# One constant of a graph layer: 3072 instead of 3328 nodes in the dense part, the two blocks between them served by gathers

## The chip, the core and the metric

The kernel runs on one core of a Trainium2 chip. The engines spoken of here are TensorE (PE; PEld is its weight load), VectorE (DVE), ScalarE (ACT), GpSimd (POOL) and SyncE (SP). The metric is the device time of one execution in microseconds (us), lower is better.

## The reference

One message-passing layer over a graph of 12,500 nodes, 200,000 edges sorted by destination, hidden size 128 and nine edge types:

```python
src_h = h[src] @ W_msg.T + b_msg
msg = src_h + edge_embed[edge_type]
messages = segment_sum(msg, dst, num_segments=12500)
h_new = gru_cell(messages, h, W_ih, W_hh, b_ih, b_hh)
out = layernorm(h + h_new)
```

Destinations are drawn as 12500 · u² with u uniform, so low node numbers receive many edges and high ones few. Of the 200,000 edges, 805.1 tiles of 128 have a destination below node 3328, and 773.1 tiles one below node 3072.

## The kernel before, in words

The kernel uses that a sum over edges of rows of x, and a count of the edge types, are all that the layer needs of the edges; the weights come afterwards. It forms these sums in two ways, and node `ND` is the border between them.

- **The dense part, nodes 0 to ND − 1.** For each run of edges that share a few destinations (a "slot" of up to 128 edges, 1684 of them in `DS`), DVE builds one-hot tables (item "B", lines 848, 851 and 854), PE multiplies them into a matrix of counts, node by source (line 1069), ACT copies it out of PSUM (line 1199), and PE multiplies the counts with all of x, which lies in SBUF as three bf16 parts (item "F", line 1083: 98 matmuls for each chunk of 128 nodes, `NQ` = 26 chunks). Items "S", "T" and "C" add up and turn a finished chunk. No row of x is fetched for an edge here.
- **The gathered part, nodes ND to 12,499.** The edges from tile `T0` on are taken 128 at a time. For each tile POOL issues one indirect DMA that fetches the 128 source rows into one of `RING` = 23 buffers (`gather`, line 590; the first 88 from x itself, the others from a copy in three bf16 parts, `x_split`). Four tiles are a group (item "G"): DVE makes one-hot tables from the destinations (lines 830 and 832), PE multiplies the gathered rows with them (line 1047 for the first 88 tiles, then line 1051; types in line 1056), and DVE adds the result to a ring of sums (item "GA", line 877). There are `NG` = 764 tiles and 191 groups. A gather waits until the buffer of 23 tiles earlier has been read; a group's matmuls wait for its four gathers.
- **The last stages.** Every block of 256 nodes (49 of them, dense ones among them) goes through the GRU and the layer norm (items "hh", "su", "rz" to "ln"; PE lines 1012, 1026 and 1029) and is stored by SP: one DMA for a gathered block, 16 small ones for a dense block (line 490). When a ring of 1024 nodes has been filled, item "wrap" folds its overflow back (DVE lines 881 and 883).

Ahead of all this the kernel looks up on the chip where each slot's edges begin: POOL issues 2 × `J` indirect DMAs, 14 of line 600 and 14 of line 606, in three pieces (the last of 6), each piece released by DVE after its passes of line 651 (one for each of the J columns). They stand in POOL's queue behind the first four gathers and ahead of the rest.

The function `schedule` writes one list of items, and PE, DVE and ACT each follow that list in its order; POOL simply issues all gathers one after another. `dense_units` spreads the dense items over the groups by their estimated cost, so that the dense part is finished a few groups before the last one:

```python
NQ = ND // FB                      # chunks of 128 nodes
CB0 = ND // BN                     # dense blocks of 256 nodes
T0 = int((E * math.sqrt(ND / N) - 3.5 * SPREAD) // (G * P)) * G
NG = TILES - T0                    # gathered tiles
SLOTS_N = len(DS)
J = -(-SLOTS_N // P)
while units and g >= LEAD and spent <= total * pace((g - LEAD) / (GROUPS - REST - LEAD)):
    w, u = units.pop(0)
    chunks.append([u])
```

The waits that POOL's queue holds are these:

```python
def gather(p, split, idx=idx):
    if p >= RING:
        pool.wait_ge(S["s_used"], p - RING + 1)
    pool.indirect_dma_start(...).then_inc(s_g[p % RING], 16)
```

Of the kernel before, what the change touches and what calls it, by code (L numbers as in the profile page):

```python
# [6 lines left out]
P = 128  # L7
G = 4
TILES = 1564
ND = 3328  # L10
BN = 256
FB = 128
RUN = 16
NQ = ND // FB
CB0 = ND // BN
MOST = 4
# [3 lines left out]
TAIL = N - (HI - 1) * P  # L20
SPREAD = math.sqrt(E * math.sqrt(ND / N) * (1 - math.sqrt(ND / N)))
T0 = int((E * math.sqrt(ND / N) - 3.5 * SPREAD) // (G * P)) * G
TC = int((E * math.sqrt(ND / N) + 4.5 * SPREAD) // P) + 2
NG = TILES - T0
# [76 lines left out]
def windows_of(run):  # L101
    out, n = [], run * RUN
    while n < (run + 1) * RUN:
        m = max([1] + [k for k in range(2, MOST + 1) if n % RUN + k <= RUN and tiles_for(n, k) == 1])
        out.append((n, m, tiles_for(n, m)))
        n += m
    return out


def even_blocks():  # L110
    work = {r: sum(t for _, _, t in windows_of(r)) for r in range(ND // RUN)}
    blocks = [[] for _ in range(NQ)]
    for r in sorted(work, key=lambda r: -work[r]):
        room = [b for b in blocks if len(b) < FB // RUN]
        min(room, key=lambda b: sum(work[k] for k in b)).append(r)
    blocks.sort(key=lambda b: sum(work[k] for k in b))
    return [r for b in blocks[:1] + blocks[:0:-1] for r in b]
# [1176 lines left out]
```

## Time and profile before

| | |
|---|---|
| three runs | 1032.72, 1033.65 and 1034.7 us, median 1033.65 us |
| the profiled execution's own time | 1031.83 us |
| its span, first to last instruction | 1029.7 us |
| mean granted clock of TensorE | 0.963 |
| PE, DVE, ACT, POOL busy | 92%, 81%, 62%, 74% of the span |
| DMA moved | 116.97 MB, 114 GB/s |

The span is cut into stages: up to about 70 us x is loaded and split and the slots are looked up, with TensorE working on the split; from about 70 to 120 us the first groups and slots run at a TensorE clock that is partly at half; from 120 to about 995 us groups, slots, F matmuls and last stages run mixed; from there to the end the last groups and blocks are finished. The profile's idle gap of an engine stands in square brackets behind an instruction, with what ended it; "issue" means that the profile shows no wait that ended it.

### The profile page before, as it was taken

To read this page: it belongs to the slowest core of one execution; us is meant where nothing else is said; L and a number is where in the kernel's file an instruction comes from. 1 tells how busy PE (TensorE), PEld (TensorE's weight loads), DVE (VectorE), ACT (ScalarE), POOL (GpSimd) and SP (SyncE) were. 2 spreads that over 40 slices of the span, in tenths; PEclk is the share of its full clock that TensorE was granted. 3 is DMA by queue.
4 is the path that set the end of the run, shared out by engine and by line. 5 is a ranking of instruction groups with operands and counts; after the bars stand their busy time and mean duration, and the time that the engine had idled before them with its cause. 6 is when DMAs were issued, how large, how long until landed. Compare 5 with 4: busy or idle time off the path is not lost.

```text
span 1029.7 us, 23001 instructions
## 1 busy us (share of the span) xinstructions
PE 947.6 (92%) x8241; PEld 627.0 (61%) x8241; DVE 839.1 (81%) x2672; ACT 636.0 (62%) x1215; POOL 760.6 (74%) x807
## 2 busy tenths in 40 slices
PE   5779899999999999999999999999999999899983
PEld 1247556666666666666666666666666666566652
DVE  8657688898888998888888888889887888798544
ACT  3674245667565866667667676667666766675532
POOL 7777777777777777777777777777777777777770
PEclk8985799999999999999999999999999999999996
DMA  8879223333333433333334334334343334343341
GB/s 258 236 221 345 53 65 91 96 96 96 95 104 86 105 101 106 100 95 100 105 97 109 93 97 106 100 94 112 93 112 94 105 100 112 94 112 98 107 120 35
DMA packets 95666, 116.97 MB, mean 114 GB/s; under 512 B 20028, under 2 KB 81272, under 8 KB 95545
## 3 DMA queue, kind: packets, MB, share of 16 engines
q0 software_dynamic: 36608, 75.94, 27.9%
q1 hardware_dynamic: 57080, 37.80, 12.5%
q10 hardware_dynamic: 1856, 1.68, 0.5%
q8 instruction: 68, 1.11, 0.4%
q14 instruction: 54, 0.43, 0.1%
HBM read 99.34 MB, written 16.00 MB: 112 GB/s over the span
## 4 chain that ended last, share of the span: by engine, by line
PE 75%; DVE 12%; ACT 5%; issue 4%; DMA 3%; SPq 1%; DVEq 0%; ACTq 0%
PE psf L1083 33%; PE psb L1069 13%; PE pAB L1012 6%; PE pAB L1026 6%; PE psg L1051 5%; DMA arena<-in_x 3%; PE psg L1047 3%; DVE ohk L848 2%; PE psg L1056 2%; PE pAB L1029 2%; DVE ohl L854 2%; ACT mem L1199 1%; DVE ohk L851 1%; PE psf L1088 1%; PE pAB L956 1%
## 5 line engine op out<-in xcount | busy, mean ns | idle before, releaser
L590 POOL DMA_INDIRECT xg<-x_split,idx x676 | 642.6, 951 | 206.0 <-issue 179.5
L1083 PE MATMUL psf<-mem 128*128 128x384 bf16 x2548 | 563.1, 327 | 6.1 <-ACT arena L1209 5.3
L1199 ACT CAST mem<-psb 128x432 f16<-128x432 f32 x832 | 403.7, 521 | 225.4 <-PE psb L1069 222.8
L1069 PE MATMUL psb<-ohk,ohl 128*128 128x108 bf16 (+3 forms) x1801 | 387.7, 259 | 20.2 <-DVE ohl L854 12.9
L848 DVE TENSOR_TENSOR ohk<-table_bank,prm 128x392 bf16<-128x392 f16 (+3 forms) x421 | 259.9, 617 | 34.2 <-PE psb L1069 32.8
L1083 PEld LDWEIGHTS psf<-mem 128*128 128x128 f16 x2548 | 219.0, 98 | 105.3 <-issue 17.5
L1069 PEld LDWEIGHTS psb<-ohk,ohl 128*128 128x128 bf16 x1801 | 166.3, 99 | 144.7 <-DVE ohl L854 22.5
L854 DVE TENSOR_TENSOR ohl<-table_bank,prm 128x512 bf16<-128x512 f16 x421 | 173.9, 413 | 0.0
L590 POOL DMA_INDIRECT xg<-in_x,idx x88 | 84.8, 963 | 26.9 <-issue 19.8
L851 DVE TENSOR_TENSOR ohk<-table_bank,sort 128x40 bf16<-128x40 f16 (+3 forms) x421 | 102.3, 243 | 0.0
L1051 PE MATMUL psg<-ohs,xg 128*128 128x56 bf16 (+9 forms) x2028 | 94.8, 195 | 2.9 <-issue 2.9
L877 DVE TENSOR_TENSOR mem<-mem,psg 128x120 f32 (+10 forms) x191 | 55.9, 293 | 50.9 <-PE psg L1056 42.8
L1051 PEld LDWEIGHTS psg<-ohs,xg 128*128 128x128 bf16 x2028 | 85.7, 97 | 17.3 <-issue 3.5
L830 DVE TENSOR_TENSOR ohs<-rel,table_bank 128x240 f32<-128x240 f16 (+10 forms) x191 | 83.3, 436 | 0.8 <-DVE flag L738 0.8
L1012 PE MATMUL pAB<-whh,xb 128*128 128x384 f32 x188 | 69.4, 492 | 0.0
L1176 ACT ACTIVATE arena<-pAB 128x512 f32<-128x512 f32 x47 | 28.1, 597 | 60.2 <-PE pAB L1029 60.1
L1176 ACT ACT_TABLE_LOAD x48 | 61.6, 1283 | 0.9
L1184 ACT ACT_TABLE_LOAD x48 | 61.6, 1283 | 0.9
L1056 PE MATMUL psg<-ohs,tohb 128*128 128x60 bf16 (+10 forms) x764 | 56.8, 197 | 0.0
L1026 PE MATMUL pAB<-wihc,mem 128*128 128x384 f32 x140 | 51.8, 493 | 0.6 <-DVE cnts L770 0.6
L784 DVE TENSOR_TENSOR arena<-pAB,arena 128x256 f32<-128x256 f32 x47 | 19.8, 421 | 36.7 <-ACT arena L1176 36.5
L1029 PE MATMUL pAB<-emw,cnts 128*128 128x512 f32 x94 | 43.4, 543 | 0.0
(148 smaller groups left out, 803.3 us busy)
## 6 DMA issues: line engine op xcount, KB each, us to landing
xg<-x_split,idx POOLq DMA_INDIRECT x676
x_split<-mem SPq DMA_DIRECT2D x24, 384.0 KB
xb<-in_xT SPq DMA_DIRECT2D x49, 128.0 KB
arena<-in_x SPq DMA_DIRECT2D x24, 256.0 KB, 7.3
arena<-in_xN SPq DMA_DIRECT2D x47, 128.0 KB
out<-arena SPq DMA_DIRECT2D x18, 128.0 KB
out<-spill SPq DMA_DIRECT2D x17, 128.0 KB
out<-spill SPq DMA_DIRECT2D x112, 8.0 KB
```

The lines of the kernel that those rows point to most:

```text
L590: pool.indirect_dma_start(out=xg[:, p % RING, :] if split else xg32(p % RING), out_offset=None, in_=x_d if split else x, in_offset=bass.In ...
L830: v.tensor_tensor(onehots(g)[0], rel[:, g, :].unsqueeze(2).to_broadcast([P, G, w]), count_up[:, 0:w].unsqueeze(1).to_broadcast([P, G, w]), ...
L848: v.tensor_tensor(nodes[:, :, :, HT:HC], numbers[:, :, HT:HC].unsqueeze(1).to_broadcast([P, k, m, HI]), key[:, a:a + k, :].unsqueeze(2).to ...
L851: v.tensor_tensor(nodes[:, :, :, 0:HT], numbers[:, :, HT:2 * HT].unsqueeze(1).to_broadcast([P, k, m, HT]), sort[:, a:a + k].unsqueeze(2).u ...
L854: v.tensor_tensor(ohl[:, a % KB:a % KB + k, :].rearrange("p k (c t) -> p k c t", t=2), count_up[:, 0:P].rearrange("p (c t) -> p c t", t=2) ...
L1012: ins = pe.matmul(pAB[:, s, H:4 * H], xb[:, i % 2, s * P:(s + 1) * P], whh[:, :], start=True, stop=False, skip_group_check=True)
L1026: pe.matmul(pAB[:, s, 0:3 * H], sums[:, s * P:(s + 1) * P], wihc[:, :], start=False, stop=False, skip_group_check=True)
L1051: ins = pe.matmul(g2[:, 0, 0:w], xg[:, p % RING, c * H:(c + 1) * H], oh16[:, j, :], start=(j == 0 and c == 0), stop=(j == G - 1 and c == 2 ...
L1069: ins = pe.matmul(psb[:, bank % NB, held * HC:(held + m) * HC], ohl[:, e % KB, :], ohk[:, e % KB, d * HC:(d + m) * HC], start=(k == 0), st ...
L1083: pe.matmul(psf[:, 0:3 * H], Bb[q % 2][0:kk, HT + h, :], xs[0:kk, h, :, :].rearrange("p c f -> p (c f)"), start=(h == 0), stop=(h == HI - ...
L1176: act.activation(rz[:, :, :], pAB[:, :, H:3 * H], ACT.Sigmoid).then_inc(S["s_rz"], 1)
L1199: act.copy(Bb[q % 2][:, :, n:n + MOST], psb[:, bank % NB, 0:MOST * HC].rearrange("p (d h) -> p h d", h=HC)).then_inc(S["s_eb"], 1)
```

## The change

One constant changes. Everything that is worked out from it changes with it.

```diff
-ND = 3328
+ND = 3072
```

| worked out from it | before | now |
|---|---|---|
| dense chunks NQ, dense blocks CB0 | 26, 13 | 24, 12 |
| first gathered tile T0 | 800 | 768 |
| gathers NG, groups | 764, 191 | 796, 199 |
| slots, columns J | 1684, 14 | 1620, 13 |
| matmuls of line 1069, of line 1083 | 1801, 2548 | 1737, 2352 |
| evictions of line 1199 | 832 | 768 |
| "zero" and "wrap" items | 35, 8 | 36, 9 |
| elements of a pass of line 651 | 816 | 784 |

In POOL's queue, early in the program, `prm<-in_dstB` is line 600, `mem<-in_rec` line 606 and `xg<-x_split` the gathers of the main part:

```order
 L590 DMA xg<-in_x,idx 128x128 x4
-L600 DMA prm<-in_dstB,ohl 128x128 x14
-L606 DMA mem<-in_rec,ohl 128x384 x14
+L600 DMA prm<-in_dstB,ohl 128x128 x13
+L606 DMA mem<-in_rec,ohl 128x384 x13
 L590 DMA xg<-in_x,idx 128x128 x84
 L479 TENSOR_LOAD flag
 L613 COMPARE_AND_BRANCH
-L590 DMA xg<-x_split,idx 128x384 x676
+L590 DMA xg<-x_split,idx 128x384 x708
```

Two look-up DMAs are gone and 32 gathers are added at the end of the row; nothing else in POOL's queue moves.

On PE, shortly before the end of the dense part, before (`psf<-mem` are F matmuls, `psg<-ohs,xg` a group's matmuls with the gathered rows, `pAB<-whh,xb` a block's last stages):

```order
L1083 MATMUL psf<-mem 128x384 x20
L1051 MATMUL psg<-ohs,xg 128x88 x12
L1056 MATMUL psg<-ohs,tohb 128x88 x4
L1083 MATMUL psf<-mem 128x384 x22
L1051 MATMUL psg<-ohs,xg 128x88 x12
L1056 MATMUL psg<-ohs,tohb 128x88 x4
L1083 MATMUL psf<-mem 128x384 x16
L1012 MATMUL pAB<-whh,xb 128x384 x2
L1083 MATMUL psf<-mem 128x384 x6
L1088 MATMUL psf<-mem,sel 128x128 x9
```

and at the same place now:

```order
L1083 MATMUL psf<-mem 128x384 x18
L1051 MATMUL psg<-ohs,xg 128x88 x12
L1056 MATMUL psg<-ohs,tohb 128x88 x4
L1083 MATMUL psf<-mem 128x384 x20
L1051 MATMUL psg<-ohs,xg 128x88 x12
L1056 MATMUL psg<-ohs,tohb 128x88 x4
L1083 MATMUL psf<-mem 128x384 x14
L1012 MATMUL pAB<-whh,xb 128x384 x2
L1083 MATMUL psf<-mem 128x384 x6
L1088 MATMUL psf<-mem,sel 128x128 x9
```

Each group has two F matmuls fewer between it and the next. From there to the last matmul the two lists agree row for row: three more groups, the last two of them among the last stages of the last blocks.

On DVE, after the last but one group (`mem<-mem,psg` is the add of a group's sums, `arena<-mem` the norm of a dense block, `cnts<-mem` the counts for the last block), from the list of now against that of before:

```order
 L809 RECIPROCAL mem<-mem 128x2
 L811 TENSOR_SCALAR arena<-mem 128x128 x2
+L881 TENSOR_TENSOR mem<-mem 128x2x96
+L883 MEMSET mem 128x2x96
 L799 BN_STATS st<-arena 128x6 x2
 L802 BN_AGGR mv<-st 128x2 x2
```

The ninth "wrap" stands there, ahead of the add of the last group.

## Rows read from the trace of the kernel before

**Rows 1.** The page, span and busy time of each engine with its instructions.

```profile
span 1029.7 us, 23001 instructions
PE 947.6 (92%) x8241; PEld 627.0 (61%) x8241; DVE 839.1 (81%) x2672; ACT 636.0 (62%) x1215; POOL 760.6 (74%) x807
```

**Rows 2.** The page, chain that ended last, shares of the span by engine.

```profile
PE 75%; DVE 12%; ACT 5%; issue 4%; DMA 3%; SPq 1%; DVEq 0%; ACTq 0%
```

**Rows 3.** Waits of POOL: who, for what, total us, times, longest us.

```profile
POOL xg L590 <- issue: 199.3, 654, 0.3
POOL xg L590 <- PE psg L1051: 25.9, 85, 0.3
```

**Rows 4.** Line 590: duration ns min/median/max, first and last start in us.

```profile
L590 POOL DMA_INDIRECT xg<-x_split,idx x676: 942/946/1187, 156.1 to 1003.4; - x169
L590 POOL DMA_INDIRECT xg<-in_x,idx x88: 940/944/1467, 6.8 to 154.8; - x88
```

**Rows 5.** Stretches from the start, line 590: busy us (instructions begun), clock, DMA share, GB/s.

```profile
0.00:500.00 500.00, 345.21 (x363) 0.95 0.46 128
...
0.00:900.00 900.00, 648.29 (x681) 0.97 0.42 116
```

**Rows 6.** The same two stretches, matmuls of line 1051 (three for each tile).

```profile
0.00:500.00 500.00, 33.86 (x804) 0.95 0.46 128
...
0.00:900.00 900.00, 80.17 (x1756) 0.97 0.42 116
```

**Rows 7.** POOL in order of time: start us, us, instruction, idle before it.

```profile
20.70 0.94 POOL L600 DMA_INDIRECT prm<-in_dstB,ohl  x1 [0.30 <-issue]
23.35 0.94 POOL L600 DMA_INDIRECT prm<-in_dstB,ohl  x1 [1.71 <-DVE ohl L655]
...
74.82 0.94 POOL L590 DMA_INDIRECT xg<-in_x,idx  x1 [0.30 <-PE psg L1047]
...
993.42 0.95 POOL L590 DMA_INDIRECT xg<-x_split,idx  x1 [0.30 <-issue]
...
1003.43 0.94 POOL L590 DMA_INDIRECT xg<-x_split,idx  x1 [0.30 <-issue]
```

**Rows 8.** DVE in order of time, the last pass of line 651.

```profile
21.60 1.06 DVE L651 TENSOR_SCALAR_CACHE_REDUCE ohk<-mem,ohl 128x816 bf16<-128x816 int32 x1
```

**Rows 9.** PE in order of time: the first group, the third from the end.

```profile
69.89 1.40 PE L1047 MATMUL psg<-ohs,xg 128*128 128x48 f32 x8 [1.20 <-issue]
...
998.03 0.64 PE L1051 MATMUL psg<-ohs,xg 128*128 128x88 bf16 x12 [2.86 <-issue]
```

**Rows 10.** Groups of instructions: count, busy us, mean ns of one, idle before.

```profile
L1083 PE MATMUL psf<-mem 128*128 128x384 bf16 x2548 | 563.1, 327 | 6.1 <-ACT arena L1209 5.3 <-ACT mem L1199 0.6
...
L1069 PE MATMUL psb<-ohk,ohl 128*128 128x108 bf16 (+3 forms) x1801 | 387.7, 259 | 20.2 <-DVE ohl L854 12.9 <-ACT mem L1199 6.8
...
L1051 PE MATMUL psg<-ohs,xg 128*128 128x56 bf16 (+9 forms) x2028 | 94.8, 195 | 2.9 <-issue 2.9
...
L1056 PE MATMUL psg<-ohs,tohb 128*128 128x60 bf16 (+10 forms) x764 | 56.8, 197 | 0.0
...
L881 DVE TENSOR_TENSOR mem<-mem 128x192 f32<-128x192 f32 x8 | 2.8, 352 | 0.0
...
L883 DVE MEMSET mem<- 128x192 f32 x8 | 1.7, 218 | 0.9
```

**Rows 11.** The end, DVE and SP's queue in order of time.

```profile
1013.01 9.24 SPq L490 DMA_DIRECT2D out<-arena  x16
...
1023.36 0.17 DVE L809 RECIPROCAL mem<-mem 128x2 f32<-128x2 f32 x1 [0.85 <-DMA out<-arena]
```

**Rows 12.** Stretches, all engines: length, PE, PEld, DVE, ACT, POOL busy; clock, DMA, GB/s.

```profile
300.00:500.00 200.00, 193.72 (x1846) 129.27 (x1845) 175.49 (x569) 133.54 (x261) 151.57 (x160) 1.00 0.38 99
...
900.00:995.00 95.00, 91.71 (x811) 62.09 (x807) 67.85 (x214) 52.53 (x96) 71.85 (x77) 1.00 0.40 108
...
70.50:111.40 40.90, 37.61 (x215) 28.39 (x213) 25.20 (x84) 17.12 (x37) 30.84 (x34) 0.50 0.86 282
```

## The prediction

> **What bounds the kernel now.** I read the page's engine table first. PE is busy 92% of the span and POOL 74% [rows 1], and the chain that ended last runs through PE for 75% and does not name POOL at all [rows 2]. Read so, PE is the bound, and a change that takes matmuls away and gives POOL work looks like a gain. The next views say otherwise.
>
> The waits of POOL come second. Its gathers show an idle gap before each of them, 654 put down to "issue" and 85 to PE, but in both rows the longest is 0.3 us [rows 3], and single rows show 0.30 us before a gather whether PE or "issue" is named [rows 7]. That is the pause between any two of these instructions, not a wait that something ended. POOL's 74% is therefore full: 0.946 us of each gather (the median) and 0.30 us of pause make 1.25 us, and nothing else fits in. The line's own view confirms it over the whole run: 676 gathers of the split kind start between 156.1 and 1003.4 us, 847.3 / 675 = 1.255 us apart, and the smallest takes 942 ns, the median 946 [rows 4]. The period does not ease with load: POOL is busy 151.57 us of 200 in the middle, where DVE is busy 175 us (88%), and 71.85 of 95 (the same 76%) near the end, where DVE is at 71% [rows 12]. So from 6.8 to 1003.4 us POOL issues one indirect DMA behind the other, 764 + 28 = 792 of them, with one real gap (below).
>
> Third, is POOL ever held, or PE ever starved? At 500 us 363 gathers have begun, and PE has begun 804 / 3 = 268 tiles of line 1051 after the 88 of line 1047, so 356; at 900 us 681 against 1756 / 3 + 88 = 673 [rows 5, 6]. POOL is 7 to 8 tiles ahead, far from the 23 at which the ring would hold it, and PE is a few microseconds behind the data. The two are in balance: PE has work for about 97% of the time that POOL gives it (193.72 us of 200) [rows 12].
>
> Last, who sets the end? The third group from the end waits 2.86 us and starts at 998.03 us [rows 9]; its last gather is the ninth from the end and starts at 993.42 us, 4.6 us earlier [rows 7]. With no other event named, that idle time is PE waiting for rows. The last gather starts at 1003.43 us, and the span ends 26.3 us later [rows 1, 7]. The length is POOL's queue plus a fixed tail.
>
> **The change part by part.**
>
> Added on POOL: 32 gathers of the split kind. At 1.255 us each that is 40.2 us. The shortest makes 0.942 + 0.30 = 1.242, and the stretch from 500 to 900 us 400 / (681 − 363) = 1.258 us [rows 4, 5]; so 39.7 to 40.3.
>
> Removed on POOL: one DMA of line 600 and one of line 606. A row of line 600 is 0.94 + 0.30 us [rows 7]; two are 2.5 us less.
>
> The one real gap: the ninth look-up DMA starts 23.35 us after 1.71 us of idleness, ended by DVE's line 655 [rows 7]. It waits for the third piece of the look-up, six columns before and five now. One pass of line 651 takes 1.06 us [rows 8], so DVE is ready 1.1 us earlier, and 13 passes over 784 instead of 816 elements give up to 4% of 13.8 us, 0.5 us, on top. The gap above the usual 0.30 us is 1.41 us; I take 1.3 away, with 1.1 and 1.4 as ends.
>
> Does POOL then run into the ring? The first gather that needs a buffer back is the 24th, at 74.82 us [rows 7]. Now it comes 3.8 us earlier, at 71.0. The first group's matmuls start at 69.89 us and take 1.40 us for four tiles [rows 9], so the first tile is read by about 70.3 us: just clear. If it isn't, up to 1 us of the saving is lost.
>
> Taken from PE: 196 matmuls of line 1083 (mean of the busy time 563.1 / 2548 = 0.221 us, 43.3 us) and 64 of line 1069 (387.7 / 1801 = 0.215, 13.8 us), against 32 tiles more of lines 1051 (3 × 94.8 / 2028 = 0.140) and 1056 (0.074), 6.9 us [rows 10]. About 50 us less. DVE and ACT lose work too. All of it is worth nothing here: PE is behind POOL in the order of the data, so it will wait longer for rows. This is the step on which the sign rests.
>
> The tail: PE's list is the same from the third group from the end on, and that group is already released by its gathers. So the 26.3 us stay. One thing is new in it, a "wrap" on DVE ahead of the last group's add, 0.352 + 0.218 us [rows 10]. What is late there is the row of 16 stores on SP, started at 1013.01 us before the wrap's place; DVE waits 0.85 us for their landing at the end [rows 11]. That covers most of the wrap; its cost lies between 0 and 0.6 us, and I take 0.2. (The block with the 16 stores stands at the same place from the end as before.)
>
> Sum: 40.2 − 2.5 − 1.3 + 0.2 = +36.6 us. On the profiled execution's own 1031.83 us (span 1029.7 and 2.1 around it) that is 1068.4 us. The median of the runs shown, 1033.65, lies 1.8 us above that execution, so the median forecast is 1070.2 us. Ends of the terms: 39.7 − 2.5 − 1.4 = +35.8, and 40.3 − 2.5 − 1.1 + 1.0 (the ring) + 0.6 = +38.3.
>
> A rule to weigh against this: the Trainium skill, "SBUF — State Buffer", section "SBUF: two separate sides", says that certain VectorE instructions lock GpSimd out of a port that it needs to write the descriptors of its DMAs, so that such a DMA seems blocked by VectorE. By it, less one-hot work on DVE would make gathers quicker. The equal busy share of POOL beside DVE at 88% and at 71% [rows 12] speaks against it.
>
> **The rivals.**
>
> *PE is the bound, and the time falls.* For it: 92% busy, 75% of the chain [rows 1, 2]. Then 50 us of matmuls less would give 1031.8 − 50 = 982 us, 984 by the median. It decides only if POOL's queue can be passed in that time: 822 DMAs from 6.8 us with the tail of 26.3 and 2.1 around leave (1031.8 − 6.8 − 26.3 − 2.1) / 822 = 1.213 us for each just to equal the time before, and the shortest in the trace needs 1.242. Against it stand also the 0.3 us gaps [rows 3].
>
> *PE falls behind, and it gets slower still.* When PE waits for rows in each group, its clock may drop. In the trace, the granted clock is at half from 70.5 to 111.4 us, behind a stretch with pauses [rows 9, 12], and PE does 37.61 us of work there that takes half at the full level: 19 us lost. POOL is then held once PE is 23 tiles behind; it has 15 tiles, 15 × 1.255 = 19 us, in hand. One such drop is just absorbed; two in a row cost about 19 us, 1089 us. For it: PE's share falls from 97% of the some 880 us between 120 and 1000 us to (0.97 × 880 − 50) / (880 + 37) = 88%. Against: the gaps are a fraction of a microsecond in each 5 us group, and the clock reads 1.00 throughout the stretch from 300 to 995 us [rows 12], where PE had pauses too. The Trainium skill, "TensorE: Matmul & The Clock Gate", section "HAM oscillation — how this bites in real kernels", tells of a kernel whose matmuls start at half the clock after every wait for data; by that this rival would be the rule, and the granted clock of the main stretch will tell.
>
> *Gathers get quicker with a quieter DVE.* If every gather fell from 1.255 to the 1.242 of the shortest, 822 × 0.013 = 11 us come back: 1059 us. Against it is the equal share above.
>
> That the kernel takes its slow branch instead can be left out: 773.1 tiles of edges lie below node 3072, between tile 768, where the gathers start, and the last one looked up at 784.
>
> **How the numbers follow.** Forecast 0.88; PE as the bound 0.04; PE falling behind 0.05; quicker gathers 0.03. The forecast's own range is 1068 to 1073 us, from the ends of its terms and a microsecond of scatter between runs. To leave a tail that is released somewhat differently inside, I state 1064 to 1077. A measurement of this kernel tells about 0.2%, 2 us, from no change. Faster is the first rival's 0.04, no change 0.01 for a mixture of it, slower 0.95.
>
> **What would show it.** POOL at 76% of every stretch with 1.25 us a gather, 708 of them of the split kind, the last one starting near 1040 us, and the end 26 us behind it. The gap at 23 us nearly gone. PE busy about 900 us in a longer span, with more idle time ahead of line 1051 put down to "issue", and fewer than 7 tiles behind POOL. The granted clock at 1.00 in the main stretch. The forecast is wrong if POOL's gaps grow past 0.3 us, if a gather's period changes, or if the span ends less than 20 or more than 30 us after the last gather's start.

## The result and the profile after

The changed kernel takes 1067.64 us (median of 8 runs, 1065.79 to 1071.37), the kernel before 1034.55 us beside it. The ratio is 1.0326, with a 95% interval of 1.0312 to 1.0340: slower by 33 us. The forecast was 1070.2 us, 35.6 above the median of 1034.55 or 36.6 on the profiled execution's own time. The measured median lies inside the stated 1064 to 1077, but just below the 1068 to 1073 that the ends of the terms had given. The profiled execution went from 1031.83 to 1066.45 us, +34.6, and its span from 1029.7 to 1064.6 us, +34.9.

The page's engine table and the chain that ended last, of the changed kernel (against [rows 1, 2]):

```profile
span 1064.6 us, 22616 instructions
PE 927.4 (87%) x8084; PEld 612.7 (58%) x8084; DVE 817.7 (77%) x2646; ACT 604.3 (57%) x1147; POOL 790.0 (74%) x837
...
PE 50%; POOL 17%; DMA 14%; issue 8%; DVE 7%; ACT 3%; DVEq 0%; SPq 0%; POOLq 0%; ACTq 0%
```

Every computing engine has less to do in a longer span, except POOL: 30 us more busy time and the same 74% of the span. In the chain PE fell from 75% to 50%, and POOL and the DMAs, nearly absent before, have 31%. POOL's share did not change when it became visible as the bound; it was full at 74% all along.

Line 590 in the changed kernel (duration in ns, first and last start in us), against [rows 4]:

```profile
L590 POOL DMA_INDIRECT xg<-x_split,idx x708: 942/946/1180, 152.2 to 1040.8; - x177
```

708 gathers of the same median, (1040.8 − 152.2) / 707 = 1.257 us apart. The waits of POOL, and what PE waits for before the gathered groups (who, for what, total us, times, longest us), against [rows 3]:

```profile
POOL xg L590 <- issue: 206.3, 677, 0.3
...
PE psg L1051 <- DMA xg<-x_split,idx: 52.7, 67, 3.2
...
POOL xg L590 <- PE psg L1051: 28.6, 94, 0.3
```

POOL still has no gap over 0.3 us in the main part. The second row is new: PE now stands idle for 52.7 us before groups whose rows have not landed; before, the same matmuls were preceded by 2.9 us of idle time [rows 10]. How far POOL is ahead shows in the gathers and the matmuls of line 1051 begun by 900 us, one row each, against [rows 5, 6]:

```profile
0.00:900.00 900.00, 651.30 (x684) 0.96 0.42 115
```

```profile
0.00:900.00 900.00, 93.52 (x1776) 0.96 0.42 115
```

684 against 1776 / 3 + 88 = 680 tiles: 4 tiles, where it was 8. Measured group by group, from the start of a group's last gather to its last tile on PE, the median over the main part fell from 7.2 to 3.7 us; the smallest is 2.6 us, and that is a gather's way from POOL to PE. The TensorE work that the change took away has become waiting: PE's idle time grew by 55 us, 35 from the longer span and 20 from less busy time.

### The profile page after: what moved, and what is told of

It reads as the page before. It is cut to its first block, busy times and chain, and to the rows that moved or that the text cites. A ratio compares the mean times of both kernels' runs of the same rounds, so it can differ in the third digit from the quotient of the medians.

```text
span 1064.6 us, 22616 instructions
## 1 busy us (share of the span) xinstructions
PE 927.4 (87%) x8084; PEld 612.7 (58%) x8084; DVE 817.7 (77%) x2646; ACT 604.3 (57%) x1147; POOL 790.0 (74%) x837
## 4 chain that ended last, share of the span: by engine, by line
PE 50%; POOL 17%; DMA 14%; issue 8%; DVE 7%; ACT 3%; DVEq 0%; SPq 0%; POOLq 0%; ACTq 0%
PE psf L1083 19%; POOL xg L590 17%; DMA xg<-x_split,idx 11%; PE psb L1069 8%; PE pAB L1012 4%; PE psg L1051 4%; PE pAB L1026 4%; DMA arena<-in_x 3%; PE psg L1047 3%; PE psg L1056 1%; PE pAB L1029 1%; PE pAB L956 1%; DVE ohl L854 1%; DVE ohk L848 1%; PE psf L1088 1%
## 5 line engine op out<-in xcount | busy, mean ns | idle before, releaser
L590 POOL DMA_INDIRECT xg<-x_split,idx x708 | 674.1, 952 | 215.7 <-issue 186.5
L1083 PE MATMUL psf<-mem 128*128 128x384 bf16 (+1 forms) x2352 | 522.4, 328 | 2.8 <-ACT arena L1209 2.6
L1199 ACT CAST mem<-psb 128x432 f16<-128x432 f32 x768 | 372.2, 521 | 252.7 <-PE psb L1069 248.8
L1069 PE MATMUL psb<-ohk,ohl 128*128 128x108 bf16 (+3 forms) x1737 | 359.8, 256 | 18.3 <-DVE ohl L854 10.6
L1083 PEld LDWEIGHTS psf<-mem 128*128 128x128 f16 (+1 forms) x2352 | 201.5, 98 | 88.7 <-issue 16.3
L1051 PE MATMUL psg<-ohs,xg 128*128 128x60 bf16 (+9 forms) x2124 | 114.7, 197 | 56.5 <-DMA xg<-x_split,idx 52.7
L877 DVE TENSOR_TENSOR mem<-mem,psg 128x112 f32 (+10 forms) x199 | 58.4, 293 | 109.4 <-PE psg L1056 104.6
L830 DVE TENSOR_TENSOR ohs<-rel,table_bank 128x224 f32<-128x224 f16 (+10 forms) x199 | 86.2, 433 | 0.8 <-DVE flag L738 0.8
L1056 PE MATMUL psg<-ohs,tohb 128*128 128x52 bf16 (+10 forms) x796 | 59.6, 197 | 0.0
L832 DVE TENSOR_TENSOR tohb<-typ,table_bank 128x72 bf16<-128x72 f16 x199 | 44.3, 222 | 0.0
```

Source lines behind the costliest of these rows:

```text
L590: pool.indirect_dma_start(out=xg[:, p % RING, :] if split else xg32(p % RING), out_offset=None, in_=x_d if split else x, in_offset=bass.In ...
L830: v.tensor_tensor(onehots(g)[0], rel[:, g, :].unsqueeze(2).to_broadcast([P, G, w]), count_up[:, 0:w].unsqueeze(1).to_broadcast([P, G, w]), ...
L1051: ins = pe.matmul(g2[:, 0, 0:w], xg[:, p % RING, c * H:(c + 1) * H], oh16[:, j, :], start=(j == 0 and c == 0), stop=(j == G - 1 and c == 2 ...
L1069: ins = pe.matmul(psb[:, bank % NB, held * HC:(held + m) * HC], ohl[:, e % KB, :], ohk[:, e % KB, d * HC:(d + m) * HC], start=(k == 0), st ...
L1083: pe.matmul(psf[:, 0:3 * H], Bb[q % 2][0:kk, HT + h, :], xs[0:kk, h, :, :].rearrange("p c f -> p (c f)"), start=(h == 0), stop=(h == HI - ...
L1199: act.copy(Bb[q % 2][:, :, n:n + MOST], psb[:, bank % NB, 0:MOST * HC].rearrange("p (d h) -> p h d", h=HC)).then_inc(S["s_eb"], 1)
```

## Where the 35 us of the profiled execution come from

POOL in order of time, changed kernel (start us, us, instruction, idle before it), against [rows 7]:

```profile
20.90 0.94 POOL L600 DMA_INDIRECT prm<-in_dstB,ohl  x1 [0.30 <-issue]
22.14 0.94 POOL L600 DMA_INDIRECT prm<-in_dstB,ohl  x1 [0.30 <-issue]
...
70.56 1.14 POOL L590 DMA_INDIRECT xg<-in_x,idx  x1 [0.35 <-PE psg L1047]
...
1030.75 0.95 POOL L590 DMA_INDIRECT xg<-x_split,idx  x1 [0.30 <-issue]
...
1040.76 0.95 POOL L590 DMA_INDIRECT xg<-x_split,idx  x1 [0.30 <-issue]
```

The real gap near 23 us is gone, all 1.41 us of it. The 24th gather starts at 70.56 us instead of 74.82, 4.3 us earlier, and its buffer is just free (0.35 us of idleness instead of 0.30). The last gather starts at 1040.76 instead of 1003.43 us, +37.3: 32 × 1.257 = 40.2, less 2.5 for two look-ups and 1.4 for the gap, makes 36.3, and the rest is a period that is 1.6 ns longer over some 700 gathers. From there to the end it is 23.9 us, where it was 26.3: −2.4. Together +34.9.

The tail is what the prediction had as fixed. PE at the third group from the end, changed kernel (start us, us, instruction, idle before it), against [rows 9]:

```profile
1032.48 0.76 PE L1051 MATMUL psg<-ohs,xg 128*128 128x88 bf16 x9 [2.87 <-DVE mem L877]
1033.44 0.40 PE L1051 MATMUL psg<-ohs,xg 128*128 128x88 bf16 x3 [0.21 <-DMA xg<-x_split,idx]
```

Here the idle time has a name: VectorE's add of the group before, at line 877; only the group's last tile waits for its rows. In the kernel before the page wrote "issue" for the same 2.86 us. That add stands in its DVE timeline:

```profile
997.60 0.33 DVE L877 TENSOR_TENSOR mem<-mem,psg 128x176 f32 x1
```

It ends at 997.93 us, and the group starts at 998.03 [rows 9]. So this group was released by DVE before, too, 4.6 us after its last gather had started, and is now released by its gather after 2.7 us. From that group on, the time to the end is 31.7 us before, and 31.2 now from the tile that waited for rows. That half microsecond is no finding: from the start of this group to the end it is between 30.0 and 33.3 us in the seven profiles here of kernels whose lists agree from there on, the wrap aside. So of the 2.4 us, 1.9 are the earlier release.

The clock of TensorE in three stretches of the changed kernel's main part (length; PE, PEld, DVE, ACT, POOL busy; clock, DMA share, GB/s):

```profile
560.00:575.00 15.00, 13.07 (x120) 9.22 (x119) 11.56 (x44) 9.50 (x18) 11.36 (x12) 0.89 0.40 107
755.00:770.00 15.00, 13.19 (x114) 8.78 (x113) 11.36 (x40) 9.17 (x19) 11.35 (x13) 0.89 0.40 107
840.00:860.00 20.00, 15.95 (x122) 10.46 (x122) 12.61 (x41) 8.74 (x17) 15.16 (x16) 0.83 0.39 106
```

A mean of 0.89 over 15 us is about 3.3 us at the lower of the two levels (1.2 instead of 2.4 GHz), 0.83 over 20 us is 6.8 us. It fell three times, for some 13 us in all, where the kernel before stayed at 1.00 in the same part [rows 12]. These are PE's longest waits in the three stretches, each just ahead of a fall or at its start:

```profile
567.86 0.49 PE L1094 MATMUL psf<-ident,added 128*128 128x128 f32 x2 [1.84 <-DVE added L889]
...
761.56 0.49 PE L1094 MATMUL psf<-ident,added 128*128 128x128 f32 x2 [1.78 <-DVE added L889]
...
849.08 0.38 PE L1051 MATMUL psg<-ohs,xg 128*128 128x80 bf16 x3 [3.23 <-DMA xg<-x_split,idx]
```

Only the last is a wait for gathered rows; the other two are waits for VectorE's sum of a chunk. The kernel before had waits of the second kind, up to 1.8 us, with no fall, so what sets off a fall is not shown. POOL's share of these stretches is 76% as everywhere, so they cost nothing.

## The experiments

**32 gathers less, all matmuls kept.** The count that a tile waits for is lowered to match.

```diff
+LEFT_OUT = set(range(121, 121 + 32 * 20, 20))
 for p in range(SWITCH * G, NG):
-    gather(p, True)
+    if p not in LEFT_OUT:
+        gather(p, True)
```

> The changed kernel without 32 of its gathers, spread evenly over the main part; for these tiles TensorE multiplies the rows that an earlier gather left in the buffer, so all matmuls, their order and all one-hot work stay. POOL's queue sets the time: 32 x 1.257 us = 40 us less, 1026 to 1029 us. TensorE's order of work, its pacing or its clock sets the time: no change, 1066 to 1069 us.

Measured: 1028.3 us, against 1033.8 us of the kernel before in the same runs, ratio 0.9941 (0.9920 to 0.9962). Line 590 (here 594), same view as above:

```profile
L594 POOL DMA_INDIRECT xg<-x_split,idx x676: 942/946/1196, 153.3 to 1001.2; - x169
```

The last gather starts 39.6 us earlier than in the changed kernel, and the median falls by 39.3 us. PE's list is that of the changed kernel and its mean clock is no higher (0.955, against 0.959), so that list can be worked off in 1028 us: neither its order nor its pacing nor its clock is what made the 33 us. The span of the profiled execution falls by 36.8 us, as its end comes 26.6 us after the last gather, where it was 23.9. This kernel has as many gathers as the one before and is 5.5 us faster by the medians. Two look-ups and the gap are worth 3.9 us; the rest is not explained, as the lag at the end is not shorter here (26.6 and 26.3 us).

**The other half alone: less work for PE in the kernel before.**

```diff
 for h in range(HI * f // PARTS, HI * (f + 1) // PARTS):
+    if 40 <= h < 48:
+        continue
```

> The kernel before without 8 of the 98 F matmuls of each chunk of 128 nodes (208 in all, about as much TensorE work as the change takes away); nothing else changes. POOL's queue sets the time: the last gather starts where it did, near 1003 us, and only the lag of TensorE and VectorE behind POOL at the end goes, 2 to 3 us, so 1031 to 1033 us. TensorE sets the time: 208 x 0.163 to 0.221 = 34 to 46 us less, 988 to 1000 us.

Measured: 1032.86 us, ratio 0.9998 (0.9987 to 1.0010): no change. Line 590, and the engine table, of this kernel:

```profile
L590 POOL DMA_INDIRECT xg<-x_split,idx x676: 942/946/1192, 155.6 to 1003.4; - x169
```

```profile
PE 924.0 (90%) x8033; PEld 607.3 (59%) x8033; DVE 839.4 (81%) x2672; ACT 633.7 (61%) x1215; POOL 760.5 (74%) x807
```

208 matmuls and 24 us of busy time are gone from the engine that has 92% of the page, and the last gather starts in the same 0.1 us. The 2 to 3 us that the first theory gave at the end did not come either. In this profile PE now waited for rows a little:

```profile
PE psg L1051 <- DMA xg<-x_split,idx: 8.3, 9, 2.3
```

Its lag behind the gathers, from the start of a group's last gather to its last tile, came down to 2.7 us, but between about 647 and 677 us, where the clock was low for 3.4 us, it grew to 8.3 us (in the kernel before from 4.0 to 6.7). The third group from the end then started 4.2 us after its last gather, where it was 4.6 before.

**PE's work put back in the changed kernel.**

```diff
-for h in hs:
+for h in [h for h in hs for _ in range(2 if 40 <= h < 48 else 1)]:
```

> The changed kernel with 8 of the 98 F matmuls of each chunk issued twice (192 in all, which puts back about what the change takes from TensorE); nothing else changes. POOL's queue sets the time: 1066 to 1071 us, with TensorE's waits for gathered rows (53 us before lines 1051 in the changed kernel) down to under 20 us and at most 2 to 3 us more at the end. TensorE sets the time: 31 to 42 us more, 1099 to 1110 us.

Measured: 1065.46 us, ratio to the kernel before 1.0306 (1.0286 to 1.0326), an interval that overlaps the changed kernel's. PE's wait for rows, in the view of the waits, fell, but only to

```profile
PE psg L1051 <- DMA xg<-x_split,idx: 29.0, 38, 2.3
```

so 192 matmuls more took 24 us of the 53 us of waiting, and 29 us are left.

**The border one block the other way.**

```diff
-ND = 3328
+ND = 3584
```

> The border one block further the other way, 3584 nodes in the dense part: 28 gathers fewer than with 3328, 196 F matmuls and 64 slot matmuls more. POOL's queue alone sets the time: 28 x 1.255 = 35 us less than before, 997 to 1000 us. The later of the two queues sets it: POOL would be done by 968 us, but TensorE, which had 97% of its time filled before, gets about 50 us more work, so 1065 to 1085 us and POOL held by the ring, with gaps over 0.3 us before its gathers.

Measured: 1081.29 us, ratio 1.0459 (1.0440 to 1.0478). Fewer gathers, and 47 us slower. The row of POOL's waits that shows why:

```profile
POOL xg L590 <- PE psg L1051: 97.5, 110, 3.6
```

Waits for PE of up to 3.6 us ahead of a gather, where no other kernel here has more than 0.5: POOL is held by the ring. By 500 us it has begun 343 gathers, and PE has begun 696 matmuls of line 1051 (stretches from the start, line 590 and line 1051, columns as in [rows 5]):

```profile
0.00:500.00 500.00, 326.15 (x343) 0.96 0.44 123
```

```profile
0.00:500.00 500.00, 29.43 (x696) 0.96 0.44 123
```

The matmuls are 232 + 88 = 320 tiles, 23 behind, all that the ring holds. Here the consumer's side is the bound; that it is PE's own work is shown by the last run. Of the three borders tried, 3328 is the one at which the two queues are about equal, and each side is steep.

**64 rows in a gather instead of 128.**

```diff
+k = P // 2 if split and p >= SWITCH * G + RING else P
-out=xg[:, p % RING, :] ...  ap=idx[:, p:p + 1]
+out=xg[0:k, p % RING, :] ...  ap=idx[0:k, p:p + 1]
```

> The changed kernel where each gather from the 111th tile on fetches 64 rows instead of 128 (the other half of the buffer keeps older rows); the number of gathers and all matmuls stay. A gather costs POOL a fixed time whatever it fetches: no change, 1065 to 1069 us, median of a gather 946 ns. It costs by the row: the period falls from 1.25 us to some 0.8 us, POOL runs to the ring's limit, and TensorE's work alone sets the time, 1000 to 1035 us.

Measured: 1038.75 us, ratio 1.0046 (1.0031 to 1.0062). Neither number came. Line 590 (here 591):

```profile
L591 POOL DMA_INDIRECT xg<-x_split,idx x708: 897/902/1093, 152.6 to 1010.6; - x177
```

Half the rows and half the bytes take 44 ns off 946, on 685 gathers 30 us, and the time falls by 29 us. By a straight line through these two points, an estimate, about 0.86 us of the 0.95, and the 0.30 us of pause, belong to the instruction, and 0.7 ns to each row. The period of 1.21 us is also near the 1.213 us at which the prediction's first rival would have let the changed kernel break even.

**The tail of the kernel before.** 14 F matmuls of the last chunk are left out, those that stand a few groups ahead of the end.

```diff
+    if q == NQ - 1 and 78 <= h < 92:
+        continue
```

> The kernel before without 14 F matmuls of the last chunk of 128 nodes, those that stand a few groups before the end. If the third group from the end is released by VectorE's add of the group before it, behind the last chunk's matmuls: 14 x 0.163 = 2.3 us earlier there, at most 2 us at the end until the gathers release it, ratio 0.998. If it is released by its gathers, as the prediction said: no change, ratio 1.000.

Measured: 1030.62 us, ratio 0.9972 (0.9960 to 0.9984), 2.9 us faster (1.7 to 4.1), an interval that holds the 2 us of the first theory and not the no change of the second; on the span of the profiled executions it is 1.0 us, with POOL 0.5 us later. PE at the third group from the end of this kernel:

```profile
995.98 1.04 PE L1051 MATMUL psg<-ohs,xg 128*128 128x88 bf16 x12 [2.89 <-DVE mem L877]
```

It starts 2.05 us earlier than before [rows 9], still named as released by DVE, and now 2.7 us after its last gather instead of 4.6. The matmuls of the last chunk stand ahead of the last stages of a block, those ahead of DVE's add, and that ahead of the group. In the second run 8 matmuls were taken from the same chunk, but earlier in it, and the third group from the end moved by 0.4 us only. So the work ahead of that group is what held it in the kernel before. The changed kernel got there earlier for another reason than two F matmuls fewer between the last groups. Eleven groups ahead of this one, the lag from the start of the last gather to the last tile was already 5.7 us before and 3.0 us in the changed kernel; at this group it is 5.0 and 2.7. PE came to the end closer behind its gathers, as it was in the whole main part.

**Both queues shorter.** 3584 nodes in the dense part, and F multiplies with two of the three bf16 parts of x; the sum of a chunk adds two parts.

```diff
-ND = 3328
+ND = 3584
-pe.matmul(psf[:, 0:3 * H], Bb[q % 2][0:kk, HT + h, :], xs[0:kk, h, :, :]...
+pe.matmul(psf[:, 0:2 * H], Bb[q % 2][0:kk, HT + h, :], xs[0:kk, h, 0:2, :]...
```

> 3584 nodes in the dense part, and F multiplies the counts with two of the three bf16 parts of x instead of three, so 256 instead of 384 columns (the sums of the dense part then hold x to two bf16 parts). POOL has 28 gathers fewer than the kernel before. If TensorE's work is what kept POOL waiting with 3584 nodes: 1372 x 2 F matmuls x 0.05 us = about 137 us less on TensorE, POOL sets the time again, 1033.8 - 35 = 999 us, less up to 2.5 us of lag. If VectorE or ScalarE is next behind TensorE: 1010 to 1050 us. If the dense part is slow for another reason: 1075 us or more.

Measured: 997.15 us, ratio 0.9644 (0.9629 to 0.9659): 37 us faster than the kernel before, at the price that the dense sums keep x to two bf16 parts. Line 590 and the engine table:

```profile
L590 POOL DMA_INDIRECT xg<-x_split,idx x648: 942/946/1200, 155.6 to 968.3; - x162
```

```profile
PE 865.5 (87%) x8411; PEld 642.5 (64%) x8411; DVE 845.6 (85%) x2699; ACT 648.5 (65%) x1283; POOL 733.4 (73%) x779
```

The last gather starts at 968.3 us, 35 us earlier than in the kernel before, and the end follows: with PE's cost lowered, the 28 gathers saved are worth their full price. Against the fourth run PE's busy time is down by 124 us and VectorE's, whose sum of a chunk is shorter, by 9. The tail is 30 us here, and the lag behind the gathers 18 us in the median, so PE, DVE or both lag behind again; which of them is next was not tried.

## Why the prediction was right, and where not

- **What bounds the kernel.** For the worth of the change this held, and it is shown from both sides: taking 32 gathers from the changed kernel is worth 39 us (first run), taking from PE in the kernel before about as much work as the change does is worth nothing (second run). The reading that carried it is that equal gaps of 0.3 us are a pause and no wait, so that 74% is a full engine. For the kernel before, "the length is POOL's queue plus a fixed tail" was half the story. No group of its main part waited for rows: its lag was never under 4.0 us, where 2.6 are enough in the changed kernel, and at the end it was 1.9 us more than the gathers asked for. So PE's list came last there, as the chain that does not name POOL had said, with POOL's queue about 2 us behind it as the next bound. Less work on PE could therefore give some 2 us at most, while more work on either queue costs nearly its full price (this change, and the fourth run).
- **Gathers, look-ups, gap.** +36.4 us was the sum of these terms, +37.3 us it became; the period grew from 1.255 to 1.257 us, the gap gave 1.4 instead of 1.3. (The first rival's 1.213 us for each DMA is 1.212 by its own division; nothing hangs on it.)
- **The tail.** This step failed: "that group is already released by its gathers. So the 26.3 us stay." It was released by DVE's add, 1.9 us later than its gathers would have allowed, and the tail became 23.9 us. The row said "issue", which names nothing; the prediction took the gathers for the cause with no row that showed it. The add's own row, ending 0.10 us before the group's start, was in the trace.
- **The wrap.** 0.2 us was set aside for it. The stores that were to cover it are not late any more; DVE's last step before the final store now waits for ScalarE, as its row in the changed kernel shows (against [rows 11]), and no separate cost can be read off:

```profile
1057.89 0.17 DVE L809 RECIPROCAL mem<-mem 128x2 f32<-128x2 f32 x1 [0.36 <-ACT mem L1184]
```

- **PE's busy time.** Forecast "about 900 us", measured 927. The term mis-sized is the 50 us of PE; busy time fell by 20. The means of [rows 10] count time that matmuls of different lines share: the first two lines alone make 950.8 us, more than the engine's 947.6, so they are not what a matmul less gives back. Taking out 208 F matmuls gave back 24 us, 0.11 us each instead of 0.221 (second run). Line 1051 grew on the page from 94.8 to 114.7 us for 96 matmuls more, which fits groups that start alone and share less, but is not shown to come from it. The clock's falls add some 6 us, an estimate from half of the 13 us at PE's 87%.
- **The clock.** "At 1.00 in the main stretch" did not hold: it fell three times, for some 13 of about 900 us. One fall came with a wait for rows, as the second rival had it, two behind waits for VectorE. POOL did not notice them, having the ring in hand as that rival's own working said. PE had 67 waits for rows, so they did not bring the lower level as a rule. The Trainium skill, "TensorE: Matmul & The Clock Gate", section "HAM oscillation — how this bites in real kernels", tells of a kernel in which every wait for data does; the trace shows no such rule in this kernel.
- **A quieter DVE.** The equal share of POOL holds in the kernels that POOL bounds with gathers of 128 rows: 151.23 us of 200 beside DVE at 80% in the changed kernel, 151.55 beside DVE at 90% in the last one. These are their rows of the stretch from 300 to 500 us, the changed kernel first (columns as in [rows 12]):

```profile
300.00:500.00 200.00, 177.86 (x1717) 118.30 (x1715) 160.84 (x531) 118.58 (x233) 151.23 (x161) 1.00 0.37 97
```

```profile
300.00:500.00 200.00, 180.50 (x1934) 135.52 (x1932) 179.45 (x587) 141.21 (x283) 151.55 (x160) 1.00 0.36 100
```

So the stall of "SBUF — State Buffer" in the Trainium skill, section "SBUF: two separate sides", is not seen in this kernel. Whether VectorE's instructions here are of the kind that it speaks of, no run shows.

## What to carry to other kernels

An engine with many equal short instructions can be full at 74% of the page: compare its period with the duration of one, and look at the longest gap and not at the sum. Where two queues run side by side and one hands the other its data, count both by the same unit (tiles begun at one time) and compare the difference with the ring's size; near what one transfer needs to land the producer is the bound, near the ring's size the consumer. In between, as in the kernel before, neither holds the other: the end shows which comes last, and what is taken off that one helps only until the other comes last. A border that moves work from one to the other is worth something only on the side of the bound. Before an idle gap marked "issue" is given a cause, look for the row of another engine that ends just before the gap does.

## What the runs showed of the hardware

An indirect DMA of 128 rows occupies POOL for 0.946 us with a pause of 0.30 us behind it, whether the row is 512 or 768 bytes [rows 4], and one of 64 rows for 0.902 us: fetching half as much saves 5% of it. In every kernel here that fetches 128 rows of the split kind the median is 946 ns.
